# Maxima sent from ScalarE's queue, stacks built in one run, and a new order of attention's items

### What does this kernel compute?

```python
xn = layernorm(layernorm_c(x)) * gamma + beta            # per row of 128 channels
Q, K, V = xn @ Wq, xn @ Wk, xn @ Wv                      # 8 heads of 32
G = sigmoid(xn @ Wg + bg)
attn = softmax(einsum('bsihd,btihd->bihst', Q, K) / sqrt(32))
vals = G * einsum('bihst,btihd->bsihd', attn, V)
x = x + vals @ Wo + bo
t = layernorm(x)                                         # the tokens
out = t + sum over the two best of 8 experts e: share_e * (gelu(t @ w1[e] + b1[e]) @ w2[e] + b2[e])
x = x + out
```

### What does the change do?

SyncE no longer sends the maxima: ScalarE issues both transfers of a group itself, right after the copy that they wait for. SyncE's iteration becomes one run: wait for K1's split and the last scores, the twelve stack transfers, and then the load of x. TensorE takes G0 ahead of the fourth `scores_for_max`, `attend_scores(2)` ahead of Q1, `attend_values(1)` behind the tokens, and V1 and the last scores ahead of the logits; `RING` swaps V1 and LG. ScalarE and VectorE follow that order; on VectorE `input_stats` goes from behind the first denominators to the head of the iteration, and `gate_values`, `share_of_b` and `first_choice` move too.

```diff
-RING = (..., "TT", "K1", "LG", "V1", "G1", "MT01")
+RING = (..., "TT", "K1", "V1", "LG", "G1", "MT01")
...
 # SyncE
             def iteration(g):
-                place_maxima(g, 1, act_read.of(g, "MT23"))
                 if g + 2 < GROUPS:
                     sp.wait_ge(ring_dve, dve_read.of(g, "K1"))
+                    sp.wait_ge(sexp_ready, COLS * (g + 1))
+                    build_stacks(g + 2, 0, STACK_DMAS)
                     if g + 4 < GROUPS:
                         load(g + 4)
-                    sp.wait_ge(sexp_ready, COLS * (g + 1))
-                    build_stacks(g + 2, 0, EARLY_DMAS)
-                if g + 1 < GROUPS:
-                    place_maxima(g + 1, 0, act_read.of(g, "MT01"))
-                if g + 2 < GROUPS:
-                    build_stacks(g + 2, EARLY_DMAS, STACK_DMAS)
...
 # ScalarE
+            def place_maxima(g, pair, n):
+                cut = slice(pair * TOK // 2, (pair + 1) * TOK // 2)
+                act.wait_ge(ring_act, n)
+                act.dma_start(stack[3 * HD:STACK_ROWS, g % 2, 0, :, cut], max_t[:, cut]).then_inc(max_in[pair], 16)
...
                     maxima("MT23", 1, count("MT23"))
-                    exponentials(g, 1)
+                    place_maxima(g, 1, act_read.of(g, "MT23"))
                 if next2:
                     project_qk("K0", g, count("K0"))
                 if here:
+                    exponentials(g, 1)
                     gates(g, 0)
...
                     maxima("MT01", 0, count("MT01"))
-                if here:
-                    gates(g, 2)
+                    place_maxima(g + 1, 0, act_read.of(g, "MT01"))
...
 # VectorE
                 if 0 < g <= GROUPS:
                     denominators(g - 1, COLS - 1)
+                if next3:
+                    n = input_stats(g + 3)
                 if next2:
                     input_lo(g, high("XT"))
                 if here:
                     column_max(g, COLS - 1)
-                if 0 < g <= GROUPS:
+                if g == GROUPS:
                     gate_values(g - 1, COLS - 1)
...
                     project_qk("Q0", g, high("Q0"))
+                if 0 < g < GROUPS:
+                    gate_values(g - 1, COLS - 1)
...
                 if here:
                     denominators(g, 0)
-                if next3:
-                    n = input_stats(g + 3)
                 if next2:
                     project_qk("K0", g, high("K0"))
...
 # TensorE
+                feature("G0")
                 if here:
                     pe.wait_ge(max_done, COLS * g + COLS - 1)
                     scores_for_max(g, COLS - 1)
-                feature("G0")
-                if here:
                     attend_scores(0)
                 value("V0")
...
                 if here:
-                    attend_values(1)
+                    attend_scores(2)
                 feature("Q1")
+                next_scores(0)
                 if 2 <= g < GROUPS + 2:
                     tokens_item(g)
                 if here:
-                    attend_scores(2)
-                next_scores(0)
+                    attend_values(1)
+                    attend_values(2)
                 feature("K1")
+                value("V1")
+                next_scores(1)
+                if here:
+                    attend_scores(3)
                 if 2 <= g < GROUPS + 3:
                     logits_item(g)
-                if here:
-                    attend_values(2)
-                next_scores(1)
-                if here:
-                    attend_scores(3)
-                value("V1")
                 feature("G1")
```

More of the change, by code:

```diff
@@ L33 @@
 SLOTS, WAITING = 8, 12
-RING = ("XT", "G0", "V0", "Q0", "MT23", "K0", "O", "Q1", "TT", "K1", "LG", "V1", "G1", "MT01")
+RING = ("XT", "G0", "V0", "Q0", "MT23", "K0", "O", "Q1", "TT", "K1", "V1", "LG", "G1", "MT01")
 PAR = {"XT": 0, "G0": 1, "V0": 0, "Q0": 1, "MT23": 0, "K0": 1, "O": 0, "Q1": 1, "TT": 0, "K1": 0, "LG": 1, "V1": 1,
@@ L246, in metaformer_block @@
         STACK_DMAS = 3 * QUAD
-        EARLY_DMAS = 2
         BLANK_AT_ONCE = 5
@@ L308, in build_stacks @@
                                  ).then_inc(stack_in[u], 16)
[L310 to L313, removed]
             sp.wait_ge(x_in[0], 16)
@@ L325, in _ @@
                 sp.dma_start(b2_twice[n:n + 1, :], b2.rearrange("e c -> (e c)").unsqueeze(0)).then_inc(b2_in, 16)
-            place_maxima(0, 0, act_read.prologue("MT01"))
             sp.wait_ge(ring_dve, dve_read.prologue("Q1"))
@@ L642, in iteration @@
                     project_qk("Q1", g, count("Q1"))
+                if here:
+                    exponentials(g, 2)
                 if 2 <= g < GROUPS + 2:
@@ L645, in iteration @@
                 if here:
-                    exponentials(g, 2)
+                    gates(g, 1)
                 if next2:
                     project_qk("K1", g, count("K1"))
-                if here:
-                    gates(g, 1)
                 if batch_at(g, 3) is not None:
@@ L654, in iteration @@
                     send_fields(batch_at(g, 5))
+                if next1:
+                    project_v("V1", g + 1, count("V1"))
                 if here:
+                    gates(g, 2)
                     exponentials(g, 3)
@@ L659, in iteration @@
                 if next1:
-                    project_v("V1", g + 1, count("V1"))
                     project_gate("G1", g + 1, count("G1"))
                     maxima("MT01", 0, count("MT01"))
-                if here:
-                    gates(g, 2)
+                    place_maxima(g + 1, 0, act_read.of(g, "MT01"))
                 if g < BLANK_DMAS:
@@ L681, in _ @@
             maxima("MT01", 0, filled.prologue("MT01"))
+            place_maxima(0, 0, act_read.prologue("MT01"))
             for g in range(GROUPS + 5):
@@ L1002, in iteration @@
                     project_qk("Q0", g, high("Q0"))
+                if 0 < g < GROUPS:
+                    gate_values(g - 1, COLS - 1)
+                if given is not None:
+                    share_of_b(given)
                 if put is not None:
@@ L1021, in iteration @@
                     aggregate(waiting(g - 1), 0 if next3 else COLS, 2 * COLS if g else COLS, n)
+                if next2:
+                    project_qk("Q1", g, high("Q1"))
                 if here:
                     denominators(g, 1)
-                if next2:
-                    project_qk("Q1", g, high("Q1"))
                 if next1:
                     column_max(g + 1, 0)
+                if here:
+                    denominators(g, 2)
+                    gate_values(g, 1)
                 if next2:
                     project_qk("K1", g, high("K1"))
-                if 2 <= g < GROUPS + 3:
-                    logits_read(g)
-                if here:
-                    gate_values(g, 1)
-                if given is not None:
-                    share_of_b(given)
                 if next1:
@@ L1038, in iteration @@
                 if here:
-                    denominators(g, 2)
+                    gate_values(g, 2)
+                if 2 <= g < GROUPS + 3:
+                    logits_read(g)
+                if chosen is not None:
+                    first_choice(chosen)
                 if next1:
                     column_max(g + 1, 2)
-                if here:
-                    gate_values(g, 2)
-                if chosen is not None:
-                    first_choice(chosen)
                 if g == 2:
@@ L1290, in iteration @@
                 if here:
-                    attend_scores(2)
-                next_scores(0)
+                    attend_values(1)
+                    attend_values(2)
                 feature("K1")
-                if 2 <= g < GROUPS + 3:
-                    logits_item(g)
-                if here:
-                    attend_values(2)
+                value("V1")
                 next_scores(1)
@@ L1300, in iteration @@
                     attend_scores(3)
-                value("V1")
+                if 2 <= g < GROUPS + 3:
+                    logits_item(g)
                 feature("G1")
```

### What did one profiled run look like?

How to read it: one execution, slowest core, us unless ns; L and a number is a source line. 1 busy time by engine, 2 the same in 40 slices (tenths; PEclk the granted TensorE clock), 3 DMA queues, 4 the chain that set the end, 5 groups by cost and what they waited for, 6 DMA issues and landing times.

```text
span 929.5 us, 25117 instructions
## 1 busy us (share of the span) xinstructions
PE 794.3 (85%) x8805; PEld 653.0 (70%) x8805; DVE 712.0 (77%) x1993; ACT 612.8 (66%) x1451; POOL 610.2 (66%) x697
## 2 busy tenths in 40 slices
PE   3799799999999999998989999898722999989984
PEld 2567677777777777777767777676511988988884
DVE  4678778897888888888898988988582766767673
ACT  2276566766677676676767766576421889888884
POOL 5426465447787677866768676677464777777775
PEclk9599899999999999999999999999755999999998
DMA  3364345445565545645445564444732333333330
GB/s 83 86 148 100 91 118 144 116 99 131 147 178 148 142 119 145 158 123 149 111 110 131 132 160 114 107 104 112 214 98 68 88 104 104 106 106 104 96 77 20
DMA packets 108266, 108.97 MB, mean 117 GB/s; under 512 B 15953, under 2 KB 75320, under 8 KB 108145
## 3 DMA queue, kind: packets, MB, share of 16 engines
q1 hardware_dynamic: 70657, 75.81, 33.0%
q0 software_dynamic: 9056, 17.14, 6.2%
q10 hardware_dynamic: 28432, 14.43, 5.6%
HBM read 27.15 MB, written 29.43 MB: 61 GB/s over the span
## 4 chain that ended last, share of the span: by engine, by line
PE 35%; DVE 25%; issue 10%; DMA 9%; ACT 7%; SPq 6%; POOL 6%; ACTq 0%; DVEq 0%; POOLq 0%
SPq L306 6%; POOL out_dram L517 4%; PE bank L1171 4%; PE bank L1163 4%; DMA out_dram<-result,rows_in 4%; PE bank L1156 4%; PE bank L1127 4%; PE bank L1219 3%; PE bank L1174 3%; DMA stack<-max_t 3%; DVE qk_parts L796 3%; PE bank L1129 3%; PE bank L1128 3%; PE bank L1188 3%; DVE row_max L801 2%
## 5 line engine op out<-in xcount | busy, mean ns | idle before, releaser
L517 POOL DMA_INDIRECT out_dram<-result,rows_in x155 | 153.5, 990 | 58.6 <-issue 39.3
L801 DVE TENSOR_REDUCE row_max<-bank 128x8 bf16<-128x1024 f32 x128 | 155.9, 1218 | 39.7 <-PE bank L1156 39.7
L446 POOL TENSOR_TENSOR rstd<-var_eps,pow_half 128x8 f32<-128x8 f32 (+1 forms) x36 | 55.0, 1528 | 197.9 <-DVE var_eps L772 171.9
L569 ACT ACTIVATE prob<-bank 128x1024 f32<-128x1024 f32 x128 | 131.2, 1025 | 62.9 <-PE bank L1163 62.1
L482 POOL DMA_INDIRECT placed<-payload,row_of x128 | 128.8, 1006 | 40.2 <-issue 35.8
L542 ACT ACTIVATE qk_parts<-bank 128x512 bf16<-128x512 f32 x128 | 76.5, 598 | 82.9 <-PE bank L1129 79.3
L796 DVE TENSOR_TENSOR qk_parts<-bank,qk_parts 128x512 bf16<-128x512 f32 x128 | 87.5, 684 | 40.0 <-ACT qk_parts L542 39.2
L698 ACT ACTIVATE act_h<-bank,pair_w 128x128 f32<-128x128 f32 x310 | 96.8, 363 | 16.3 <-PE bank L1377 15.7
L1127 PE MATMUL bank<-t_hi,w_hi 128*128 128x512 f32 x192 | 91.9, 479 | 16.9 <-DVE qk_parts L796 11.3
L1377 PE MATMUL bank<-in_t,pair_w 128*128 128x128 f32 x620 | 96.3, 279 | 0.2
L1388 PE MATMUL bank<-w_pairs,act_h 128*128 x620 | 95.3, 276 | 0.1
(11 more groups left out here) (155 smaller groups left out, 2055.9 us busy)
## 6 DMA issues: line engine op xcount, KB each, us to landing
stack<-qk_parts SPq DMA_DIRECT2D x384, 128.0 KB
placed<-blank ACTq DMA_DIRECT2D x31, 332.5 KB
rows_in<-placed SPq DMA_DIRECT2D x155, 66.5 KB
xres<-in_x_dram SPq DMA_DIRECT2D x32, 256.0 KB, 2.7
out_dram<-result,rows_in POOLq DMA_INDIRECT x155, 2.3
placed<-payload,row_of POOLq DMA_INDIRECT x128, 3.4
b_pairs<-blank SPq DMA_DIRECT2D x1, 1777.8 KB
stack<-max_t SPq DMA_DIRECT2D x64, 4.0 KB
```

The costliest lines, as they stand in the source:

```text
L517: nc.gpsimd.indirect_dma_start(out_rows, bass.IndirectOffsetOnAxis(ap=rows_in[:, t % RING_IN, NUMBER:ROW].bitcast(I32), axis=0), result[:, ...
L569: nc.scalar.activation(prob[:, c % 2], score_exp, ACT.Exp, scale=SCALE).then_inc(prob_ready, 1)
L801: nc.vector.tensor_reduce(row_max[:, c, :], score_max, AX_X, ALU.max).then_inc(max_done, 1)
```

### How fast was the old version?

| what | us |
|---|---|
| time, median of 3 runs | 932.32 (929.93 to 932.71) |
| the profiled execution's own time | 931.26 |
| its span | 929.5 |
| TensorE busy in 200 to 300 us of the span | 93.09 of 100 |
| VectorE busy in the same stretch | 85.80 |
| TensorE idle, 100 to 640 us: before scores (L1163), for the maxima's transfer | 8.1 |
| the same before the logits (L1219), for the split of Q or K | 7.7 |
| the same before V's items (L1127, 128x256), for t_lo | 14.7 |
| from issue to landing of a load of x (L291), median of 32 | 2.7 |

### What was predicted before the run?

TensorE was taken to set the time in the attention stage. The sum was 932 + 168 (V0 later) + 48 (lower clock) - 10 (waits given back) = 1138 us, with a range of 1090 to 1175 us.

### Faster or slower?

Run time went up by 26.5%.

The changed kernel takes 1181.6 us (median of 4 runs, 1177.62 to 1184.07) against 932.5 us: a ratio of 1.2646, with a 95% interval of 1.2588 to 1.2704, or 249 us more.

What follows compares the result with a forecast made beforehand.

Steps and rivals of the forecast that it cites:

- a load moved late and its reader moved early, on one loop: SyncE's load of x behind twelve stack transfers, VectorE reading it ahead of input_lo: V0 starts 6.0 us later, 28 times.
- the new ring order and ScalarE's queue: TensorE's waits for the maxima's transfer (8.1 us) and at the logits (7.7 us): some 10 us given back.
- The pause: TensorE ahead of V0, which waits for t_lo: 6.0 us later in each of 28 iterations, 168 us.
- The clock: TensorE behind each pause: granted clock falls, next 4 us run at 0.57, 1.7 us lost, 28 times, 48 us.
- The rival: Loads of x land before VectorE comes to them, only removed waits count: 916 us; chance of faster 0.03.

### Why was the prediction wrong in size and right in direction?

**The main cause: a load moved late and its reader moved early, on one loop.** It was argued that SyncE's load of x, put behind twelve stack transfers, would come too late for VectorE, which now wants it at the head of the next iteration; that V0, TensorE's next item, would wait for VectorE; and that the delay would be paid every iteration, because the next stacks start from scores that follow this V0. The runs bear this out. With the load alone put back ahead of the stacks the changed kernel fell from 1181.6 to 963.0 us, 219 of the 249 us, and VectorE's wait for x from 224.6 to 6.5 us. On average V0 started 13.9 us after the last scores in the changed kernel, 7.3 with the load put back and 5.8 in the kernel before. The two moves alone, in the kernel before, gave 1231.8 us in one run. And with only `input_stats` put back to its old place and the load still late, the time was 982.2 us: neither move makes the large loss without the other.

**The term that failed: "the new ring order and ScalarE's queue should give back most of that, say 10 us".** It was taken from waits of the kernel before, 8.1 us for the maxima's transfer and 7.7 us ahead of the logits. The wait ahead of the logits did nearly go, but the one for the maxima grew: with the load of x first, what is left of the change is 30 us slower than the kernel before (963.0 against 933.2), and TensorE waits 40.7 us for maxima instead of 9.4. The runs take this apart into three parts, of which one is a gain:

- The new order of items, counted as a gain, is a loss. With all transfers sent as in the kernel before, and only the order of items and `input_stats` at the head of VectorE's list kept, the kernel took 973.0 us against 935.7, 37 us more, and TensorE waited 55.6 us for maxima. Why is not shown in full: the scores that need the second maxima now start a median of 3.3 us after their copy instead of 5.8, but most of the wait, 43.6 us, is for the first maxima.
- ScalarE's queue is a gain, and a larger one than forecast. With the maxima sent from ScalarE instead of SyncE, and still two stack transfers issued ahead of the first maxima and ten behind, the time fell from 973.0 to 946.2 us, and the wait for the first maxima from 43.6 to 20.2 us.
- The single run of twelve stack transfers takes much of that away. With the twelve issued in one run, as in the change, and nothing else altered, the time is 963.0 us, 17 us more. The prediction read where the maxima's transfer was issued from and not what it would meet on its way: issued in the middle of such a run it took 3.9 us until its scores started, and behind one 2.5 us were enough.

The Trainium skill says in DMA: Bandwidth & Descriptors, section Issuing engines are not separate DMA queues, that DMAs started from several engines run on the same 16 DMA engines and interleave, and that starting them from several saves only the sequencer's time to issue. On the first point the traces agree: the 3.9 us inside SyncE's run against 2.5 us behind it are for a transfer on ScalarE's queue. On the second they show more than issue time saved: where TensorE waited for the first maxima, its scores started a median of 3.7 us after the issue on SyncE's queue and 2.6 us on ScalarE's, with the same two transfers ahead and ten behind.

This term is 40 of the 44 us by which the forecast of 1138 us was short. With +30 in place of -10 the same sum gives 932 + 168 + 48 + 30 = 1178 us. That this is so near is partly luck: pause and clock were forecast at 216 us together and the late load cost 219, but the pause was put too low and the clock's price is known only within bounds.

**The pause, forecast at 28 x 6.0 = 168 us, measured 192 us.** This is TensorE's wait for t_lo, 204.7 us in the changed kernel against 12.9 with the load first. Counted from the last scores, V0 was forecast 12.6 us away, 6.0 more than in the one iteration read; the average of the 28 passes is 13.9, which is 6.6 more than with the load first. Both parts of the way were a little longer than in the rows read: twelve transfers took 8.79 us instead of 8.35 in the pass shown, and the load landed in a median of 3.3 us instead of 2.7 (in that pass 4.8 us until VectorE read it). Why the load landed later is not shown; with the load first the median is 3.1.

**The clock, forecast at 28 x 1.7 = 48 us, was there; its price is known only as 24 us or more.** Over the 4 us from the start of V0 the granted clock was 0.50 to 0.62 of full speed in all 28 passes, and TensorE's busy time is 38.6 us longer than with the load first. With the pause filled by matmuls on constants, the clock stayed at full speed there in 27 of the 28, and the time fell by 24 us, to 1157.8. The stretch from V0 to the next last scores became 1.8 us shorter a pass, close to the 1.7 forecast, but V0 started 0.8 us later, which the added matmuls may have caused. So the price lies between 24 and some 50 us.

**The rival, 916 us if the loads still came in time and only the removed waits counted, fell.** VectorE waited 224.6 us for loads, and with the load put back in time the kernel was still slower than before, 963.0 us.

**What stays open:** which of the moved items makes the new order lose 37 us, as neither they nor `input_stats` were moved one at a time, and with it the last 10 us between 946.2 us (load first, maxima on ScalarE's queue, ten stack transfers held back) and the kernel before. TensorE waits 30.6 us for maxima there. The second maxima's scores now come ahead of Q1; in one iteration of the trace before they started 5.3 us after the copy (299.45 to 304.73) without a wait, and in one of this kernel 3.6 us after it (306.81 to 310.44), after a wait of 0.70 us.

### What carries over to other kernels?

When a change moves a transfer later in its queue, find its reader in every engine's list and ask if the reader moved as well: each move may be within its slack, and both together may close a loop in which every iteration pays the whole delay. Follow the loop once around in microseconds of the trace; if it is longer than the present iteration, it is the new iteration. And for a small transfer on which the next matmul waits, count what is issued around it, whatever queue it is issued from, and measure the change of queue apart from the change of order.

### What did the runs show of the hardware?

A 4 KB transfer on ScalarE's queue took 3.9 us from its issue to the start of its reader while SyncE's run of twelve 128 KB transfers was being issued, and no more than 2.5 us once it was over. With two such transfers issued ahead of it and ten behind, where TensorE waited for it, the median was 2.6 us from ScalarE's queue (26 places) and 3.7 us from SyncE's own (30 places).

Waits far shorter than an iteration were also followed by a lower clock. In the kernel with the load first TensorE was busy for 0.77 of 2.5 us (310.0 to 312.5), 1.76 us of it waiting for maxima; over the next 4 us, busy for 3.97, its granted clock was 0.60 of full speed. That kernel spent 810.4 us in the same matmuls that took 794.2 us with ten stack transfers held back as well; the mean granted clocks of their four runs were 0.926 to 0.937 and 0.938 to 0.951.
